# Pairwise products: the middle load moves to ScalarE's queue, beside the head load

## What was changed

The middle load is issued by ScalarE, ahead of its loop of stores, and no longer by SyncE between head and far. The far load is then SyncE's second. Sizes, semaphores, waits and all computation stay as they were.

```diff
         @block.sync
         def _(sp):
             sp.dma_start(inputs_sb[:, 0:IN_HEAD], head[:, :]).then_inc(head_loaded, 16)
-            sp.dma_start(inputs_sb[:, IN_HEAD:IN_MIDDLE], middle[:, :]).then_inc(middle_loaded, 16)
             sp.dma_start(inputs_sb[:, IN_MIDDLE:], far[:, :]).then_inc(far_loaded, 16)
             sp.wait_ge(stored, 16 * len(PIECES))
 
         @block.scalar
         def _(act):
+            act.dma_start(inputs_sb[:, IN_HEAD:IN_MIDDLE], middle[:, :]).then_inc(middle_loaded, 16)
             for n, (a, z) in enumerate(SPANS):
                 act.wait_ge(products_ready, n + 1)
                 place = out[a * P:z * P].rearrange("(p c) -> p c", p=P)
                 act.dma_start(place, products[:, a:z]).then_inc(stored, 16)
```

## The computation

```python
def reference(inputs_A, inputs_B, W):              # A, B: (512, 32, 64)  W: (32, 64, 64), float32
    proj = jnp.einsum('bfe,fde->bfd', inputs_A, W)
    p = proj[:, :, None, :] * inputs_B[:, None, :, :]
    return p.reshape(512, 32 * 32, 64)
```

## Where the time went without the edit

| | before |
|---|---|
| measured, median of 3 | 59.18 us |
| profiled execution's own time | 58.75 us |
| its span on the slowest core | 57.0 us (cores 56.4 to 57.0) |
| VectorE busy | 35.4 us (62%), 17 products |
| TensorE matmuls busy | 6.8 us (12%) |
| GpSimd busy | 1.7 us (3%) |
| DMA queue of the stores | 16.78 MB, 82.3% of 16 engines |
| DMA queue of the loads | 1.57 MB, 10.3% of 16 engines |
| granted TensorE clock | 1.0 on all cores |

### One profiled run, no edit

One profiled execution on the slowest core, in us unless ns is written; L12 is line 12 of the kernel. 1 busy time (PEld: TensorE's weight loads), 2 busy tenths in 40 slices (PEclk: granted clock), 3 DMA queues, 4 the chain that ended last, 5 costly groups with the idle time before them and its releaser, 6 DMA issues.

```text
span 57.0 us, 227 instructions; the slowest of 8 cores (56.4 to 57.0 us)
## 1 busy us (share of the span) xinstructions
PE 6.8 (12%) x80; PEld 6.2 (11%) x80; DVE 35.4 (62%) x17; POOL 1.7 (3%) x5
## 2 busy tenths in 40 slices
PE   0030060089980000000000000000000000000000
PEld 0020050089970000000000000000000000000000
DVE  0008089999999999999999999999910000000000
POOL 1000000900000000000000000000000000000000
DMA  0789988599999999999999999999999999999970
GB/s 0 215 254 225 243 312 335 233 385 437 403 357 334 362 380 334 374 351 357 339 345 345 368 357 362 368 339 351 362 322 374 368 351 368 345 339 345 362 276 6
DMA packets 2880, 18.35 MB, mean 322 GB/s; under 512 B 320, under 2 KB 320, under 8 KB 960
## 3 DMA queue, kind: packets, MB, share of 16 engines
q10 hardware_dynamic: 2448, 16.78, 82.3%
q1 hardware_dynamic: 432, 1.57, 10.3%
HBM read 1.57 MB, written 16.78 MB: 322 GB/s over the span
## 4 chain that ended last, share of the span: by engine, by line
DVE 56%; DMA 11%; DVEq 4%; SPq 1%; issue 0%
DVE products_sb L135 56%; DMA inputs_sb<-middle 11%; DVEq L50 4%; SPq L78 1%
## 5 line engine op out<-in xcount | busy, mean ns | idle before, releaser
L135 DVE TENSOR_TENSOR products_sb<-ps_proj,inputs_sb 128x2048 f32<-128x2048 f32 (+1 forms) x17 | 35.4, 2157 | 6.1 <-PE ps_proj L105 4.3
L121 PE MATMUL ps_proj<-inputs_sb,a_twice 64*128 64x64 f32 x48 | 5.4, 419 | 3.3 <-POOL a_twice L94 3.3
L121 PEld LDWEIGHTS ps_proj<-inputs_sb,a_twice 64*128 64x128 f32 x48 | 5.2, 328 | 3.5 <-POOL a_twice L94 3.5
L105 PE MATMUL ps_proj<-inputs_sb 64*64 64x64 f32 x32 | 1.4, 325 | 6.8 <-DMA inputs_sb<-head 3.7
L105 PEld LDWEIGHTS ps_proj<-inputs_sb 64*64 64x64 f32 x32 | 1.0, 213 | 7.0 <-DMA inputs_sb<-head 3.7
L94 POOL COPY a_twice<-inputs_sb 128x1536 f32<-128x1536 f32 x1 | 1.5, 1462 | 9.6 <-DMA inputs_sb<-far 9.6
L160 POOL MEMSET const-float32-0.0<- 128x1 f32 x1 | 0.1, 98 | 0.2 <-issue 0.2
L160 POOL MEMSET const-bfloat16-1.0<- 128x1 bf16 x1 | 0.1, 101 | 0.0
L160 POOL MEMSET const-uint8-127<- 128x1 uint8 x1 | 0.1, 101 | 0.0
L160 POOL MEMSET const-float32-1.0<- 128x1 f32 x1 | 0.1, 98 | 0.0
## 6 DMA issues: line engine op xcount, KB each, us to landing
products<-products_sb ACTq DMA_DIRECT2D x15, 1024.0 KB, 9.9
products<-products_sb ACTq DMA_DIRECT2D x2, 512.0 KB, 4.8
inputs_sb<-far SPq DMA_DIRECT2D x1, 768.0 KB, 8.4
inputs_sb<-middle SPq DMA_DIRECT2D x1, 448.0 KB, 6.1
inputs_sb<-head SPq DMA_DIRECT2D x1, 320.0 KB, 2.9
```

Of the source, the lines that this page charges most:

```text
L105: last = nc.tensor.matmul(ps_proj[half * ROWS:(half + 1) * ROWS, q, h, k * E:(k + 1) * E], aw[rows, 0:ROWS], aw[rows, ROWS:AW], start=True ...
L121: last = nc.tensor.matmul(ps_proj[:, q, h, k * E:(k + 1) * E], a_twice[rows, j - DOUBLED, :, :].rearrange("p o r -> p (o r)"), aw_sb[rows, ...
L135: nc.vector.tensor_tensor(products[:, a:z].rearrange("p (h g e) -> p h g e", h=2, e=E), proj.to_broadcast(shape), b.to_broadcast(shape), A ...
```

## Measured

Change in run time: +2.5%.

The kernel became slower: 60.52 us median of six runs (60.31 to 60.95) against 59.21 us (59.01 to 59.34), a ratio of 1.0252, 95% interval 1.022 to 1.0285 (the two medians alone give 1.022). The profiled execution took 60.54 us, with a span of 58.8 us on its slowest core, core 2 again.

What follows compares the result with a forecast made beforehand. The prediction took stores to bound the kernel from about 11.4 us on. Of 0.55 us gained at the second product's start it kept 0.45: 59.18 - 0.45 = 58.73, rounded to 58.75 us, between 58.2 and 59.35.

Steps and rivals of the forecast that it cites:

- What bounds the kernel: From about 11.4 us on, stores bind at about 355 GB/s; moving the first whole product moves the end.
- the DMA engines' gap before the saturated stretch: Slice from 9.98 to 11.40 us, half busy at 233 GB/s: 0.7 us to gain, perhaps 0.5 us in the two before.
- What the change removes: Middle load no longer behind head load, SyncE's issue time shorter, VectorE's wait gone; second product 0.55 us earlier.
- the issue time: On SyncE, ahead of the far load: moving the middle load's issue away takes off 0.42 us.
- far limited nothing: Far load, right behind head on SyncE: lands earlier than 10.0 us and is no limit.
- VectorE's wait of 1.73 us between the first and the second product: On VectorE: the wait disappears because middle has landed; second product starts at 6.7 instead of 7.29 us.
- when head lands: Loads sharing 16 engines evenly at 254 GB/s: head through at about 4.8 us, 1.1 us later; first product near 5.5 us.
- The 0.6 us allowed from the last byte to the first matmul: After head's last byte: 0.6 us to its first matmul, included in both loads landing by 5.4 us at the latest.
- The strongest way to slower: Early loads: ScalarE's queue wins bandwidth, second product at 7.6 us, 59.5 us; slower by over 0.5% had chance 0.15.

## Afterwards

### Why the prediction was wrong

**The cause.** Issued beside each other on two queues, the head and the middle load move side by side, and the small load that everything waits for lands only 0.2 to 1.4 us ahead of the larger one. The first matmul starts at 5.2 to 7.7 us on the eight cores and not at 3.5 to 4.3 us, the first product at up to 8.3 us, and each core's span is that start plus 50.2 to 50.7 us. Holding the first product until the middle load had landed, with all loads as they were, took 59.82 us against 58.95 (ratio 1.0164); the far load put beside head in place of the middle one took 61.23 us (1.0396); both queues at work on head's bytes alone took 59.28 us (1.0061). The loss is the sharing, and it grows with the partner. Most of it is the middle load's: with the far load issued only when head had landed, the first matmul still started at 5.69 us on the mean of the cores, against 3.92 before and 6.56 with the change. Slower loads in all aren't the cause: by 5.5 us 0.80 MB of the loads had ended on the mean of the cores, before 0.77.

The Trainium skill, "DMA: Bandwidth & Descriptors", section "Queues, rings and completion order", says that a DMA engine takes its queues in turn, packet by packet. The trace agrees: at 4.5 us on the slowest core 106 of 128 packets of head and 69 of middle had ended; before, 128 and 97.

**What bounds the kernel: right.** The stores saturate from about 11 us on, and what moves the start of the product stream moves the end: with the first product alone held behind the middle load, 0.8 of the 1.25 us by which that puts off the second product reached the end, on the mean of the cores. That the forecast was about the right stretch is why the error is one of sign and not of place: the DMA engines' gap before the saturated stretch got emptier, 40 GB/s in the slice from 8.8 to 10.3 us, where before the slice at half load moved 233.

**What the change removes: right about the issue time, and the wait went for another reason.** The middle load was issued 0.42 us earlier, as forecast, and the far load 0.47. Far landed 0.4 us earlier on the slowest core, but not on the mean of the cores: there GpSimd, which waits for it, began at 9.52 us and before at 9.45. As forecast, far limited nothing. VectorE's wait of 1.73 us between the first and the second product disappeared, as forecast too. It disappeared because the first product came late, not because the second came early: the second now starts at about 9.4 us, not 7.29.

The Trainium skill, "DMA: Bandwidth & Descriptors", section "Issuing engines are not separate DMA queues", says that issuing from several engines at once saves only the sequencer's time. The trace agrees: the 0.42 us of the middle load's issue is what it saved here.

**The step that failed: when head lands.** The prediction shared the bytes evenly at 254 GB/s, had the first matmul start at about 4.8 us, and both loads landed by 5.4 us "at the latest". Measured, head landed between 5.2 and 7.6 us, on six of eight cores after 5.4 and on five after 6. Two things were wrong in that bound. It took the rate of one good slice, where the slices of the slowest core after the change run at 77, 299, 146 and 248 GB/s. And it took a load as landed when its bytes were through at a mean rate, while a load has landed when its last packet has. On the slowest core 116 of head's 128 packets had ended by 4.84 us, but the last at 7.02. Put off, head's last packets meet a stretch in which single packets are slow: on this core one of head's took over 0.5 us before (0.51), ten after, the longest 1.29, with a median of 0.10 in both. What slows them stays open. The 0.6 us allowed from the last byte to the first matmul wasn't the fault: 0.47 us before, 0.49 after.

A better figure stood in the rows before: there the two loads, in line, were both in at 7.26 us on the slowest core, and loads that take turns end near each other. With 7.26 us for head, and 0.69 us from its landing to the first product, that product starts at 7.95 us, and the sign follows; 7.46 and 8.15 us were measured. So close a match is partly luck. Before, all of middle's packets on this core but one had ended by 5.67 us, and that one took 1.54 us. On the mean of the cores the figure holds (middle in at 6.8 us before, head at 6.5 after), core by core it is off by up to 2 us.

The Trainium skill, "DMA: Bandwidth & Descriptors", section "Why a DMA increments its semaphore by 16 and not by 1", says that the engines of one DMA finish independently and that only the full count means that all data is there. The 2.2 us between the 116th and the last of head's packets is what that cost here.

**The strongest way to slower had the right landing for the wrong reason, and was mis-sized.** It had ScalarE's queue win most of the early bandwidth, so that head lands with middle or after it, at 5.7 us, and 59.5 us in the end. ScalarE's queue didn't win: at 4.5 us on the slowest core 0.27 MB of head had ended and 0.25 MB of middle. Head landed shortly before middle, up to 2 us later than 5.7 us, and the time was 60.52 us.

**What stays open.** The metric is the slowest core, and the delay is uneven. In the profiled execution cores 0, 2, 5 and 6 began their first product at 8.1 to 8.3 us, the others at 5.8 to 6.8. Taking the cores as pairs 0 and 1, 2 and 3, and so on, in 23 of the 24 pairs of six executions one core spanned 58.1 us or more and its partner 57.1 or less. The earliest cores didn't lose (56.2 and 56.1 us on cores 3 and 7, before 56.8 and 56.4). On the four late cores 0.61 to 0.69 MB of the loads had ended by 5.5 us, on the other four 0.87 to 1.01. So the sharing puts head off on every core (the first matmul came 0.9 us later at the least), and something between two cores sets who bears most of it. The Trainium skill, "HBM Reference", section "Specifications (TRN2)", says that two cores share one memory domain. That the pair's loads meet there is an inference; no run here had a core without its partner.

### What to carry to other kernels

Here a second queue moved hardly more bytes in the first microseconds (0.80 MB by 5.5 us on the mean core against 0.77), and the load put beside another one took turns with it. So the load that the first compute waits for should have no company until it is through; issue it first, with the others behind it on its own queue, as the kernel before does. Holding a later load back until the first has landed is no cure: with the far load held so, the changed kernel took 60.74 us.

To estimate when a load lands that will share, take from the trace the landing of the last of the loads that will share, and not bytes over a rate; here that was right on the mean and up to 2 us off on a core. A load has landed when its last packet has. And when the metric is the slowest of 8 cores, look at all cores' first product: here the one that is latest is the time.

### What the runs showed of the hardware

- The packets on ScalarE's queue began later than those on SyncE's, though both were issued at 0.74 us: in the changed kernel head's first packet starts at 1.71 to 2.08 us on the eight cores, middle's at 2.25 to 2.73 us. With head's load split in halves over both queues the first packets start at 2.03 to 2.38 and 2.53 to 3.05 us.
- A single packet can hold a load. With the far load held until head had landed, one of head's packets on the slowest core took 1.62 us (median 0.10) and ended 1.06 us after all the others. In the kernel before, on all eight cores together, 39 of the 1201 load packets that began before 3.5 us took over 0.5 us, and 159 of the 904 that began from 3.5 to 5.5 us. What slows them stays open.
- In the early loads the engines are busy but move little for about a microsecond: 0.68 to 1.02 of DMA share at 114 to 182 GB/s from 5 to 6 us on core 2, after and before. It is there in both kernels and its cause is open; before, head was long through when it came.

Core 2 after, then core 2 before (DMA share and GB/s are the last two columns):

```profile
2.00:5.00 3.00, 0.00 (x0) 0.00 (x0) 0.00 (x0) 0.00 (x0) 1.00 0.97 221
5.00:6.00 1.00, 0.00 (x0) 0.00 (x0) 0.00 (x0) 0.00 (x0) 1.00 0.68 114
```
```profile
2.00:5.00 3.00, 0.49 (x8) 0.31 (x8) 0.67 (x1) 0.00 (x0) 1.00 0.91 265
5.00:6.00 1.00, 0.00 (x0) 0.00 (x0) 0.56 (x1) 0.00 (x0) 1.00 1.02 182
```
